# One kernel, four conditioned layers: all engines in a new order from batch 6 on, and two residuals on other engines

## The chip, the cores and the metric

The kernel runs on one core of one Trainium2 chip. The time is the device time of one execution in microseconds. Before the change it is 86.64 us (median of 3 runs, 86.17 to 86.69).

## The reference

Eight batches of x (256 tokens by 256 features, float32) pass through four layers, each with a residual. The weights of layers 0, 2 and 3 and the kind of mask of layer 1 are chosen per batch by an index.

```
x = x + (x @ W0[i0] + b0[i0])                                  # layer 0
s = tanh(x @ W1 + b1) @ v                                      # layer 1: one score per token
p = softmax(where(mask[i1], s, -1e30))                         #   mask: prefix, suffix, or all but the token itself
x = x + (p @ x) / count(mask)
x = x + (x @ W2[i2].T + b2[i2])                                # layer 2
z = relu(x @ Wd[i3] + bd[i3])                                  # layer 3
y = x + z @ Wu[i3] + bu[i3]
x = x + (y - mean(y)) / sqrt(var(y) + 1e-5) * g[i3] + b[i3]
```

## The kernel before

All inputs come in by DMA, one tile of weights per batch and layer, from the queues of SyncE and ScalarE. The work on one batch is a chain of some twenty steps, and the eight batches are run as a software pipeline: each engine has its list of steps written out by hand, in a loop over b in which it works on batches b, b-1, b-2 and b-3 in turn, followed by a hand-written tail. An engine takes its list strictly in order, and semaphores tie the lists together. LAST is 7. The loops of TensorE (line 412), VectorE (592) and ScalarE (742) run over b = 0 to 6; then come the tails from lines 432, 620 and 759. GpSimd's list ends at lines 882 to 897. SyncE stores the outputs in order of batch.

The steps of one batch b, in order, with line numbers:

- TensorE l0 (304), VectorE x1 (457): layer 0.
- TensorE token_block (310), two halves: the scores' hidden values and, with the identity added into the weights, x + x@W2.T as v. VectorE score_bias (463), ScalarE score_tanh (667), VectorE score_sums (468), ScalarE copy_v (671).
- TensorE score_rows (321), into the bank that adapter_down also uses; VectorE block_maxima and row_maxima (474, 484); ScalarE key_exps, row_exps, other_exps (675 to 687).
- TensorE key_sum_rows (331): a matmul with ones, into the bank ps_p0 that pool also writes. VectorE row_sums, row_sums_inverse, row_denominators, normalise_weights, normalise_probs (490 to 510).
- TensorE transpose_probs (337), ScalarE copy_probs (692), TensorE pool (348), ScalarE own_rows (696), VectorE x3 (515): layers 1 and 2 are then done; x3 is feature-major.
- TensorE adapter_down (360), VectorE bottleneck_bias (523), ScalarE bottleneck_relu (703).
- TensorE x3_to_tm (370): x3 transposed to token-major into ps_y. This bank is free once y_normalise of the batch before has read it. ps_y then holds x3, which has to be read for the last residual before adapter_up (396) adds z @ Wu onto it.
- That reading is done in two ways. For batches 0 to 4 ScalarE's copy_x3 (707) copies it to x3_tm, adapter_up waits for the copy, and GpSimd's output_residual (826) adds the bias row: x3c. For batches 5 and 6 (DRAIN is 5) VectorE's residual (553) does both in one pass from ps_y, and adapter_up waits for that. Batch 7 has banks of its own and needs neither.
- VectorE y_stats, y_mean_var, y_var_eps (527 to 537), GpSimd y_rstd (832), VectorE y_shift (575), ScalarE y_normalise (711), GpSimd scale and output_sum (840, 845), SyncE store (242).
- Batches 6 and 7 end otherwise: VectorE's centre (560) and vector_out (564) make the output from ps_y, rstd and x3c. vector_out(6) waits for rstd(6). For batch 7 statistics, rstd and output go by halves of 128 tokens.

Of the kernel before, what the change touches and what calls it, by code (L numbers as in the profile page):

```python
# [7 lines left out]
ALU = mybir.AluOpType  # L8
# [33 lines left out]
EPS = 1e-5  # L42
WARMUP = 12
LAST = BATCHES - 1

DRAIN = LAST - 2


def build(nc, x_first, xT, w0, w2, w3, rows, ids, out):
    with ExitStack() as ctx:  # L50
# [11 lines left out]
        def sem(name):  # L62
            return ctx.enter_context(nc.semaphore(name))
# [19 lines left out]
        gc_sb = each("gc_sb", [P, 2 * DIM])  # L83
# [118 lines left out]
        probt_ready = sem("probt_ready")  # L202
        z_ready = sem("z_ready")
        x3tm_ready = sem("x3tm_ready")
        residual_ready = sem("residual_ready")
        ntm_ready = sem("ntm_ready")

        x3c_ready = sem("x3c_ready")
# [4 lines left out]
        def all_of(b, per_batch=1):  # L213

            return (b + 1) * per_batch
# [82 lines left out]
        def _(pe):  # L298
# [31 lines left out]

            def key_sum_rows(b):
                pe.wait_ge(ekey_ready, all_of(b))
                if b > 1:
                    pe.wait_ge(x3fm_ready, all_of(b - 2, TB * CH))
                nc.tensor.matmul(key_sums, ones[:, :], prob_t[b][:, 0:TB, P], start=True, stop=True).then_inc(ksum_done, 1)

# [58 lines left out]

            def adapter_up(b):
                pe.wait_ge(z_ready, all_of(b))
                if b < DRAIN:
                    pe.wait_ge(x3tm_ready, all_of(b))
                elif b < LAST:  # L400
                    pe.wait_ge(residual_ready, all_of(b - DRAIN))
                for s in range(TB):
                    nc.tensor.matmul(y_blocks[b][s], z_fm[b][:, s * P:(s + 1) * P], wt_sb[b][:, WU:WU + DIM],  # L403
                                     start=False, stop=True, skip_group_check=True).then_inc(up_done, 1)
# [7 lines left out]
            for b in range(LAST):  # L412
                B, C, D = 0 <= b - 1, 0 <= b - 2, 0 <= b - 3
                token_block(b, 0)
                if D:
                    adapter_up(b - 3)
                if C:
                    key_sum_rows(b - 1)
                    pool(b - 2)
                token_block(b, 1)  # L420
                if b == 1:
                    key_sum_rows(0)
                if C:
                    adapter_down(b - 2)
                if b + 2 < BATCHES:
                    l0(b + 2)
                if B:
                    transpose_probs(b - 1)
                if C:
                    x3_to_tm(b - 2)  # L430
                score_rows(b)
            adapter_up(LAST - 3)
            key_sum_rows(LAST - 1)
            pool(LAST - 2)
            token_block(LAST, 0)
            token_block(LAST, 1)
            adapter_down(LAST - 2)
            x3_to_tm(LAST - 2)
            score_rows(LAST)
# [2 lines left out]
            key_sum_rows(LAST)  # L442
            pool(LAST - 1)
            adapter_down(LAST - 1)
            x3_to_tm(LAST - 1)
            transpose_probs(LAST)
            adapter_up(LAST - 1)
            pool(LAST)
            adapter_down(LAST)
            x3_to_tm(LAST)  # L450
            last_residual_to_tm()
# [4 lines left out]
        def _(dve):  # L456
# [93 lines left out]
                dve.wait_ge(meanvar_ready, TB * LAST + s + 1)  # L550
                nc.vector.tensor_scalar(veps[LAST][:, s:s + 1], meanvar[LAST][:, s, 1:2], EPS, None, ALU.add).then_inc(veps_ready, 1)

            def residual(b):
                dve.wait_ge(gc_in[b], 16)
                dve.wait_ge(x3t_done, all_of(b))
                nc.vector.tensor_tensor(x3c[b][:, :, :], ps_y[:, :].rearrange("p (s d) -> p s d", s=TB),
                                        gc_sb[b][:, DIM:2 * DIM].rearrange("p (o d) -> p o d", o=1).to_broadcast([P, TB, DIM]),
                                        ALU.add).then_inc(residual_ready, 1)

            def centre(b, s):  # L560
                nc.vector.scalar_tensor_tensor(centred[b][:, s, :], y_blocks[b][s], meanvar[b][:, s, 0:1],  # L561
                                               gc_sb[b][:, 0:DIM], ALU.subtract, ALU.mult).then_inc(centred_ready, 1)
# [1 line left out]
            def vector_out(b, s):  # L564
                dve.wait_ge(centred_ready, TB * (b - LAST + 1) + s + 1)
                dve.wait_ge(rstd_ready, all_of(b) + (s if b == LAST else 0))
                if b == LAST:
                    dve.wait_ge(last_residual_done, 1)
                else:
                    dve.wait_ge(residual_ready, all_of(b - DRAIN))  # L570
                nc.vector.scalar_tensor_tensor(out_dve[b][:, s, :], centred[b][:, s, :], rstd[b][:, s:s + 1],  # L571
                                               residual_last[:, s * DIM:(s + 1) * DIM] if b == LAST else x3c[b][:, s, :],
                                               ALU.mult, ALU.add).then_inc(vector_out_ready, 1)
# [15 lines left out]
            x1(0)  # L589
            x1(1)  # L590
            dve.wait_ge(ident_ps_ready, 1)
            for b in range(LAST):
                B, C, D = 0 <= b - 1, 0 <= b - 2, 0 <= b - 3
                if D:
                    y_stats(b - 3)
                    y_mean_var(b - 3)
                    y_var_eps(b - 3)
                if C:
                    x3(b - 2)
                if B:  # L600
                    row_sums(b - 1)
                    row_sums_inverse(b - 1)
                if D:
                    y_shift(b - 3)
                if B:
                    row_denominators(b - 1)
                    normalise_weights(b - 1)
                score_bias(b)
                if B:
                    normalise_probs(b - 1)  # L610
                if C:
                    bottleneck_bias(b - 2)
                score_sums(b)
                if b + 2 < BATCHES:
                    x1(b + 2)
                block_maxima(b)
                row_maxima(b)
                if b == 0:
                    bias_rows()
            y_stats(LAST - 3)  # L620
            y_mean_var(LAST - 3)
            y_var_eps(LAST - 3)
            x3(LAST - 2)
            y_shift(LAST - 3)
            row_sums(LAST - 1)
            row_sums_inverse(LAST - 1)
            row_denominators(LAST - 1)
            normalise_weights(LAST - 1)
            score_bias(LAST)
            normalise_probs(LAST - 1)  # L630
            score_sums(LAST)
            bottleneck_bias(LAST - 2)
            residual(LAST - 2)
            block_maxima(LAST)
            row_maxima(LAST)
            y_stats(LAST - 2)
            y_mean_var(LAST - 2)
            y_var_eps(LAST - 2)
            x3(LAST - 1)
            y_shift(LAST - 2)  # L640
            row_sums(LAST)
            row_sums_inverse(LAST)
            row_denominators(LAST)
            normalise_weights(LAST)
            normalise_probs(LAST)
            bottleneck_bias(LAST - 1)
            residual(LAST - 1)
            y_stats(LAST - 1)
            y_mean_var(LAST - 1)
            y_var_eps(LAST - 1)  # L650
            x3(LAST)
            for s in range(TB):
                centre(LAST - 1, s)
            bottleneck_bias(LAST)
            for s in range(TB):
                vector_out(LAST - 1, s)
            for s in range(TB):
# [8 lines left out]
        def _(act):  # L666
# [72 lines left out]
            act.wait_ge(ident_ready, 1)  # L739
            nc.scalar.activation(table_warm[:, :], ones[:, 0:1], ACT.Exp)  # L740

            for b in range(LAST):
                B, C, D = 0 <= b - 1, 0 <= b - 2, 0 <= b - 3
                if C:
                    own_rows(b - 2)
                score_tanh(b)
                if D:
                    y_normalise(b - 3)
                if C:
                    bottleneck_relu(b - 2)  # L750
                copy_v(b)
                if B:
                    copy_probs(b - 1)
                if C:
                    copy_x3(b - 2)
                key_exps(b)
                row_exps(b)
                other_exps(b)
            own_rows(LAST - 2)
            y_normalise(LAST - 3)  # L760
            score_tanh(LAST)
            bottleneck_relu(LAST - 2)
# [15 lines left out]
        def _(pool):  # L778
# [64 lines left out]
                    nc.gpsimd.tensor_tensor(scaled[b][:, s, :], n_tm[b][:, s, :], gc_sb[b][:, 0:DIM], ALU.mult).then_inc(scaled_ready, 1)  # L843

            def output_sum(b):
                if b < DRAIN:
                    pool.wait_ge(x3c_ready, all_of(b, TB))
                else:
                    pool.wait_ge(residual_ready, all_of(b - DRAIN))
                if b >= 3:  # L850
                    pool.wait_ge(stored[b % 3], 16 * (b // 3))
                for s in range(TB):
                    pool.wait_ge(scaled_ready, TB * b + s + 1)
                    nc.gpsimd.tensor_tensor(out_tm[b][:, s, :], scaled[b][:, s, :], x3c[b][:, s, :], ALU.add).then_inc(out_ready, 1)  # L854
# [33 lines left out]
                output_residual(b - 2)  # L888
            y_rstd(LAST - 3)
            scale(LAST - 3)  # L890
            y_rstd(LAST - 2)
            output_sum(LAST - 3)
            y_rstd(LAST - 1)
            scale(LAST - 2)
            output_sum(LAST - 2)
            last_rstd(0)
            last_rstd(1)

# [37 lines left out]
```

## Time and profile before

| | |
|---|---|
| median of 3 runs | 86.64 us |
| the profiled execution | 86.26 us |
| its span, first to last instruction | 84.5 us |
| TensorE busy | 73.6 us, 87% of the span |
| VectorE busy | 57.9 us, 69% |
| ScalarE busy | 42.4 us, 50% |
| GpSimd busy | 42.3 us, 50% |
| mean granted clock of TensorE | 0.982 |

Rows are in microseconds from the start of the span. In a timeline each line is a start, a duration, the engine, the line of the kernel, the operation, what it writes and reads, and how many instructions are merged; in brackets stands how long the engine was idle before it and whose end it waited for. PE is TensorE, DVE VectorE, ACT ScalarE, POOL GpSimd. In the chain of waits each piece is a start, a duration and the work that the end of the program hung on at that time.

### The profile page before, as it was taken

How to read it: one execution, taken by the hardware profiler on the slowest of the kernel's cores; microseconds unless marked ns; L12 is line 12 of the kernel's file. 1: busy time of each engine (PE TensorE's matmuls, PEld its weight loads, DVE VectorE, ACT ScalarE, POOL GpSimd, SP SyncE). 2: the span in 40 equal slices, each digit the busy share in tenths (PEclk: the TensorE clock that was granted, in tenths of full speed). 3: DMA queues.
4: the chain of work that ended last, by engine and by line, in shares of the span. 5: the costliest groups of instructions: out<-in, count | busy, mean ns of one | idle time of the engine just before them, and what ended most of it. 6: DMA issues, size and time to landing. Idle time of an engine off the chain costs nothing.

```text
span 84.5 us, 1614 instructions
## 1 busy us (share of the span) xinstructions
PE 73.6 (87%) x384; PEld 58.8 (70%) x384; DVE 57.9 (69%) x268; ACT 42.4 (50%) x131; POOL 42.3 (50%) x94
## 2 busy tenths in 40 slices
PE   4999999997999999999999999987699956759900
PEld 4998877765869778986889688944587744647600
DVE  0100535869397789679867978793799899379990
ACT  0000064536806772975598378819866894442000
POOL 6420417543100565897398439646965036019820
PEclk9999999999999999999999999999999999999975
DMA  0888899997999999972003000300030000300072
GB/s 0 246 256 209 262 343 406 393 390 209 246 266 246 390 405 398 388 282 89 0 8 124 0 0 0 124 4 0 0 124 0 0 0 8 124 0 0 0 274 98
DMA packets 7098, 13.34 MB, mean 158 GB/s; under 512 B 802, under 2 KB 1058, under 8 KB 7090
## 3 DMA queue, kind: packets, MB, share of 16 engines
q1 hardware_dynamic: 5776, 10.73, 37.6%
q10 hardware_dynamic: 1314, 2.52, 8.9%
q8 instruction: 3, 0.05, 0.3%
q14 instruction: 5, 0.04, 0.1%
HBM read 11.13 MB, written 2.11 MB: 157 GB/s over the span
## 4 chain that ended last, share of the span: by engine, by line
PE 48%; DVE 18%; SPq 12%; DMA 7%; issue 6%; ACT 5%; POOL 1%; DVEq 0%
PE ps_v L317 14%; PE ps_l L306 8%; PE ps_y L403 7%; DMA wt_sb<-w_dram 7%; PE ps_p L356 6%; PE ps_sd L366 6%; SPq L219 4%; DVE x_fm L519 3%; PE ps_y L377 3%; DVE stats L530 3%; SPq L228 3%; ACT n_tm L714 2%; DVE out_dve L571 2%; DVE centred L561 2%; SPq L246 2%
## 5 line engine op out<-in xcount | busy, mean ns | idle before, releaser
L317 PE MATMUL ps_v<-wt_sb,x_fm 128*128 128x320 f32 x64 | 19.5, 435 | 0.3 <-POOL wt_sb L818 0.3
L317 PEld LDWEIGHTS ps_v<-wt_sb,x_fm 128*128 128x128 f32 x64 | 11.2, 190 | 3.7 <-POOL wt_sb L818 0.5
L843 POOL TENSOR_TENSOR scaled<-n_tm,gc_sb 128x256 f32<-128x256 f32 x12 | 8.5, 730 | 7.7 <-ACT n_tm L714 7.7
L306 PE MATMUL ps_l<-x_fm,w_sb 128*128 128x256 f32 x48 | 11.4, 381 | 0.0
L366 PE MATMUL ps_sd<-x_fm,wt_sb 128*128 128x257 f32 x32 | 9.0, 403 | 2.0 <-DVE x_fm L519 2.0
L834 POOL TENSOR_TENSOR rstd<-veps,half_neg 128x2 f32<-128x2 f32 x7 | 4.9, 702 | 11.1 <-DVE veps L539 11.1
L830 POOL TENSOR_TENSOR x3c<-x_tm,gc_sb 128x256 f32<-128x256 f32 x10 | 7.1, 729 | 6.5 <-ACT x_tm L709 6.5
L519 DVE SCALAR_TENSOR_TENSOR x_fm<-ps_t,ps_p,own 128x128 f32<-128x128 f32 x32 | 9.2, 349 | 1.4 <-ACT own L700 1.4
L306 PEld LDWEIGHTS ps_l<-x_fm,w_sb 128*128 128x128 f32 x48 | 9.0, 190 | 1.3
L818 POOL TENSOR_TENSOR wt_sb<-wt_sb,ident 128x256 f32<-128x256 f32 x8 | 5.8, 726 | 7.7 <-DMA wt_sb<-w_dram 7.7
L356 PE MATMUL ps_p<-prob_t,v_tm 128*128 128x129 f32 x64 | 9.0, 284 | 0.0
L854 POOL TENSOR_TENSOR out_tm<-scaled,x3c 128x256 f32<-128x256 f32 x12 | 8.8, 758 | 0.0
L366 PEld LDWEIGHTS ps_sd<-x_fm,wt_sb 128*128 128x128 f32 x32 | 4.9, 188 | 5.5 <-issue 4.1
L403 PE MATMUL ps_y<-wt_sb,z_fm 128*128 128x256 f32 x28 | 7.4, 386 | 1.5 <-ACT x_tm L709 0.8
L700 ACT ACTIVATE own<-ps_p,shift 128x256 f32<-128x256 f32 x16 | 6.8, 471 | 2.4 <-PE ps_p L356 1.9
L356 PEld LDWEIGHTS ps_p<-prob_t,v_tm 128*128 128x128 f32 x64 | 7.9, 192 | 0.1
L669 ACT ACTIVATE ps_v<-pre 128x128 f32<-128x128 f32 x8 | 2.2, 281 | 10.9 <-DVE pre L465 10.8
L530 DVE BATCH_NORM_STATS2 stats<-ps_y 128x6 f32<-128x256 f32 x14 | 5.3, 423 | 3.3 <-PE ps_y L403 3.3
L684 ACT ACTIVATE prob<-nmasked,nmax 128x128 f32<-128x128 f32 x16 | 6.3, 394 | 2.0 <-DVE nmax L487 2.0
L460 DVE SCALAR_TENSOR_TENSOR x_fm<-ps_l,w_sb,x_fm 128x256 f32<-128x256 f32 x12 | 5.3, 480 | 2.9 <-PE ps_l L306 2.9
L403 PEld LDWEIGHTS ps_y<-wt_sb,z_fm 128*128 128x128 f32 x28 | 5.1, 189 | 3.2 <-issue 1.4
L740 ACT ACT_TABLE_LOAD x1 | 1.3, 1283 | 11.3 <-issue 11.3
(86 smaller groups left out, 137.5 us busy)
## 6 DMA issues: line engine op xcount, KB each, us to landing
wt_sb<-w_dram SPq DMA_DIRECT2D x8, 257.5 KB, 6.3
w_sb<-w_dram SPq DMA_DIRECT2D x8, 257.0 KB, 5.3
gc_sb<-table_dram SPq DMA_DIRECT2D x8, 256.0 KB, 6.9
wt_sb<-w_dram SPq DMA_DIRECT2D x5, 321.0 KB, 5.5
out_dram<-out_tm SPq DMA_DIRECT2D x6, 256.0 KB, 2.0
x_fm<-xT_dram ACTq DMA_DIRECT2D x4, 256.0 KB, 5.0
wt_sb<-w_dram ACTq DMA_DIRECT2D x3, 321.0 KB, 5.7
x_fm<-xT_dram SPq DMA_DIRECT2D x3, 256.0 KB, 5.8
```

The lines of the kernel that those rows point to most:

```text
L306: mm = nc.tensor.matmul(l0_bank[b][:, m * SEQ:(m + 1) * SEQ], w0_sb[b][:, k * DIM + m * P:k * DIM + (m + 1) * P], x0_fm[b][:, k, :], start ...
L317: mm = nc.tensor.matmul(ps_v[:, s * 512:s * 512 + V_COLS], x1_fm[b][:, k, s * P:(s + 1) * P], wt_sb[b][:, k * V_COLS:(k + 1) * V_COLS], st ...
L356: mm = nc.tensor.matmul(pooled[m][:, j, :], v_tm[b][:, j, m * P:(m + 1) * P], prob_t[b][:, j, 0:P + 1], start=True, stop=True)
L366: mm = nc.tensor.matmul(down, wt_sb[b][:, WD + k * BOT:WD + (k + 1) * BOT], x3_fm[b][:, k, :], start=(k == 0), stop=(k == CH - 1))
L403: nc.tensor.matmul(y_blocks[b][s], z_fm[b][:, s * P:(s + 1) * P], wt_sb[b][:, WU:WU + DIM], start=False, stop=True, skip_group_check=True) ...
L519: nc.vector.scalar_tensor_tensor(x3_fm[b][:, m, j * P:(j + 1) * P], weight_rows[:, j * P:(j + 1) * P], pooled[m][:, 1 - j, P:P + 1], own[b ...
L530: nc.vector.bn_stats(stats[b][:, s, :], y_blocks[b][s]).then_inc(stats_ready, 1)
L684: nc.scalar.activation(prob[b][:, j, :], nmasked[b][:, j, :], ACT.Exp, bias=nmax[b][:, j:j + 1], scale=-1.0, accum_out=psum_row[b][:, j:j ...
L700: nc.scalar.activation(own[b][:, m, :].rearrange("p (j n) -> p j n", j=TB), pooled[m][:, :, 0:P], ACT.Identity, bias=shift[b][:, m:m + 1]) ...
L830: nc.gpsimd.tensor_tensor(x3c[b][:, s, :], x3_tm[b][:, s, :], gc_sb[b][:, DIM:2 * DIM], ALU.add).then_inc(x3c_ready, 1)
L843: nc.gpsimd.tensor_tensor(scaled[b][:, s, :], n_tm[b][:, s, :], gc_sb[b][:, 0:DIM], ALU.mult).then_inc(scaled_ready, 1)
L854: nc.gpsimd.tensor_tensor(out_tm[b][:, s, :], scaled[b][:, s, :], x3c[b][:, s, :], ALU.add).then_inc(out_ready, 1)
```

## The change

The loops of VectorE and ScalarE end one iteration earlier, and iteration 6 and the tail of each are written out in a new order. On TensorE iteration 6 has score_rows and x3_to_tm ahead of transpose_probs(5), key_sum_rows(6) moves behind token_block(7) and waits there for x3(5), transpose_probs(7) goes ahead of x3_to_tm(6), and pool(7) ahead of adapter_up(6). residual(5) and residual(6) of VectorE go; copy_x3 of ScalarE and output_residual of GpSimd take their place, and adapter_up, output_sum and vector_out wait for those. GpSimd's tail has output_residual(5) and (6) in it, and y_rstd(6) behind output_sum(5).

```diff
 def key_sum_rows(b):
     pe.wait_ge(ekey_ready, all_of(b))
-    if b > 1:
+    if b == LAST - 1:
+        pe.wait_ge(x3fm_ready, all_of(b - 1, TB * CH))
+    elif b > 1:
 def adapter_up(b):
     pe.wait_ge(z_ready, all_of(b))
-    if b < DRAIN:
+    if b < LAST:
         pe.wait_ge(x3tm_ready, all_of(b))
-    elif b < LAST:
-        pe.wait_ge(residual_ready, all_of(b - DRAIN))
 # TensorE, in the loop
-                if B:
-                    transpose_probs(b - 1)
-                if C:
-                    x3_to_tm(b - 2)
-                score_rows(b)
+                if b == LAST - 1:
+                    x3_to_tm(b - 2)
+                    score_rows(b)
                     transpose_probs(b - 1)
...
 # TensorE, tail
             adapter_up(LAST - 3)
-            key_sum_rows(LAST - 1)
             pool(LAST - 2)
             token_block(LAST, 0)
             token_block(LAST, 1)
+            key_sum_rows(LAST - 1)
             adapter_down(LAST - 2)
...
             adapter_down(LAST - 1)
+            transpose_probs(LAST)
             x3_to_tm(LAST - 1)
-            transpose_probs(LAST)
+            pool(LAST)
             adapter_up(LAST - 1)
-            pool(LAST)
             adapter_down(LAST)
 # VectorE: the loop ends at b = 5; then
+            y_stats(LAST - 4)
+            y_mean_var(LAST - 4)
+            y_var_eps(LAST - 4)
+            x3(LAST - 3)
+            y_shift(LAST - 4)
+            score_bias(LAST - 1)
+            row_sums(LAST - 2)
+            row_sums_inverse(LAST - 2)
+            bottleneck_bias(LAST - 3)
+            row_denominators(LAST - 2)
+            normalise_weights(LAST - 2)
+            score_sums(LAST - 1)
+            normalise_probs(LAST - 2)
+            block_maxima(LAST - 1)
+            row_maxima(LAST - 1)
             y_stats(LAST - 3)
             y_mean_var(LAST - 3)
             y_var_eps(LAST - 3)
             x3(LAST - 2)
             y_shift(LAST - 3)
+            score_bias(LAST)
             row_sums(LAST - 1)
             row_sums_inverse(LAST - 1)
             row_denominators(LAST - 1)
             normalise_weights(LAST - 1)
-            score_bias(LAST)
+            bottleneck_bias(LAST - 2)
+            score_sums(LAST)
             normalise_probs(LAST - 1)
-            score_sums(LAST)
-            bottleneck_bias(LAST - 2)
-            residual(LAST - 2)
...
             x3(LAST - 1)
-            y_shift(LAST - 2)
             row_sums(LAST)
             row_sums_inverse(LAST)
+            y_shift(LAST - 2)
...
             bottleneck_bias(LAST - 1)
-            residual(LAST - 1)
+            x3(LAST)
             y_stats(LAST - 1)
             y_mean_var(LAST - 1)
             y_var_eps(LAST - 1)
-            x3(LAST)
+            bottleneck_bias(LAST)
             for s in range(TB):
                 centre(LAST - 1, s)
-            bottleneck_bias(LAST)
 # ScalarE: the loop ends at b = 5; then
+            own_rows(LAST - 3)
+            y_normalise(LAST - 4)
+            score_tanh(LAST - 1)
+            bottleneck_relu(LAST - 3)
+            copy_x3(LAST - 3)
+            copy_v(LAST - 1)
+            copy_probs(LAST - 2)
+            key_exps(LAST - 1)
+            row_exps(LAST - 1)
             own_rows(LAST - 2)
+            other_exps(LAST - 1)
             y_normalise(LAST - 3)
             score_tanh(LAST)
             bottleneck_relu(LAST - 2)
+            copy_x3(LAST - 2)
             copy_v(LAST)
...
             copy_probs(LAST)
+            copy_x3(LAST - 1)
             own_rows(LAST)
 # GpSimd, tail
             scale(LAST - 3)
+            output_residual(LAST - 2)
             y_rstd(LAST - 2)
             output_sum(LAST - 3)
+            scale(LAST - 2)
+            output_residual(LAST - 1)
+            output_sum(LAST - 2)
             y_rstd(LAST - 1)
-            scale(LAST - 2)
-            output_sum(LAST - 2)
             last_rstd(0)
```

## Rows read from the trace of the kernel before

**Rows 1.** The page, chain that ended last, by engine

```profile
PE 48%; DVE 18%; SPq 12%; DMA 7%; issue 6%; ACT 5%; POOL 1%; DVEq 0%
```

**Rows 2.** Stretches: length, busy (instructions) of PE, PEld, DVE, ACT, POOL, clock, DMA

```profile
69.80:76.20 6.40, 4.19 (x24) 3.11 (x24) 4.52 (x20) 2.73 (x6) 1.89 (x3) 1.00 0.13 44
...
80.30:84.50 4.20, 0.02 (x1) 0.00 (x0) 1.91 (x5) 0.00 (x0) 0.61 (x2) 0.64 0.52 187
```

**Rows 3.** Timeline of VectorE: x3(4), and the maxima of 6 and 7

```profile
54.81 1.15 DVE L519 SCALAR_TENSOR_TENSOR x_fm<-ps_t,ps_p,own 128x128 f32<-128x128 f32 x4
...
59.29 0.42 DVE L477 TENSOR_REDUCE nbmax<-ps_sd 128x2 f32<-128x256 f32 x1 [1.41 <-PE ps_sd L328]
...
66.39 0.41 DVE L477 TENSOR_REDUCE nbmax<-ps_l 128x2 f32<-128x256 f32 x1
```

**Rows 4.** Timeline of ScalarE, iteration 6

```profile
57.04 0.28 ACT L669 ACTIVATE ps_v<-pre 128x128 f32<-128x128 f32 x1 [1.88 <-DVE pre L465]
57.26 1.00 ACT L714 ACTIVATE n_tm<-ps_y,nmean,rstd 128x256 f32<-128x256 f32 x2
...
58.51 0.59 ACT L673 COPY v_tm<-ps_v 128x512 f32<-128x512 f32 x1
58.97 0.40 ACT L694 COPY prob_t<-ps_t 128x256 f32<-128x256 f32 x1
59.24 0.62 ACT L709 COPY x_tm<-ps_y 128x512 f32<-128x512 f32 x1
```

**Rows 5.** Timeline of TensorE: adapter_up(4), token_block(7)

```profile
60.00 1.10 PE L403 MATMUL ps_y<-wt_sb,z_fm 128*128 128x256 f32 x4 [0.82 <-ACT x_tm L709]
...
62.05 2.32 PE L317 MATMUL ps_v<-wt_sb,x_fm 128*128 128x320 f32 x8
```

**Rows 6.** Chain of waits (start, duration, work): x3(6) to adapter_up(6)

```profile
69.01 0.86 DVE x_fm L519 x3
...
70.52 1.03 ACT n_tm L714 x2
...
71.59 0.67 PE ps_y L377 x4
...
72.35 0.70 DVE x3c L556
...
73.19 1.12 PE ps_y L403 x4
```

**Rows 7.** Timelines of VectorE and ScalarE in the tail

```profile
71.26 0.61 DVE L512 SCALAR_TENSOR_TENSOR prob_n<-prob,ps_p 128x128 f32<-128x128 f32 x2
...
74.33 0.76 DVE L530 BATCH_NORM_STATS2 stats<-ps_y 128x6 f32<-128x256 f32 x2 [1.28 <-PE ps_y L403]
...
75.49 1.14 DVE L519 SCALAR_TENSOR_TENSOR x_fm<-ps_t,ps_p,own 128x128 f32<-128x128 f32 x4
76.54 0.86 DVE L561 SCALAR_TENSOR_TENSOR centred<-ps_y,meanvar,gc_sb 128x256 f32<-128x256 f32 x2
...
77.53 1.36 DVE L571 SCALAR_TENSOR_TENSOR out_dve<-centred,rstd,x3c 128x256 f32<-128x256 f32 x2
78.87 0.43 DVE L543 BATCH_NORM_STATS2 stats<-ps_v 128x6 f32<-128x256 f32 x1
...
74.84 0.86 ACT L700 ACTIVATE own<-ps_p,shift 128x256 f32<-128x256 f32 x2 [1.74 <-PE ps_p L356]
```

**Rows 8.** Timeline of GpSimd: output_sum(4), rstd(6), output_sum(5)

```profile
69.74 1.40 POOL L854 TENSOR_TENSOR out_tm<-scaled,x3c 128x256 f32<-128x256 f32 x2
75.66 0.70 POOL L834 TENSOR_TENSOR rstd<-veps,half_neg 128x2 f32<-128x2 f32 x1 [4.51 <-DVE veps L539]
...
77.70 1.77 POOL L854 TENSOR_TENSOR out_tm<-scaled,x3c 128x256 f32<-128x256 f32 x2
```

**Rows 9.** Durations by line (ns, min/median/max, first and last start): y_shift, vector_out(6)

```profile
L577 DVE SCALAR_TENSOR_TENSOR nmean<-meanvar,rstd x6: 149/150/423, 32.5 to 70.1; 128x2 f32<-128x2 f32 x6
...
L571 DVE SCALAR_TENSOR_TENSOR out_dve<-centred,rstd,x3c x2: 489/717/945, 77.5 to 77.9; 128x256 f32<-128x256 f32 x2
```

More of the change, by code:

```diff
@@ L44 @@
 LAST = BATCHES - 1
-DRAIN = LAST - 2
 def build(nc, x_first, xT, w0, w2, w3, rows, ids, out):
@@ L204, in build @@
         x3tm_ready = sem("x3tm_ready")
-        residual_ready = sem("residual_ready")
         ntm_ready = sem("ntm_ready")
@@ L426, in _ @@
                     l0(b + 2)
-                if B:
+                if b == LAST - 1:
+                    x3_to_tm(b - 2)
+                    score_rows(b)
                     transpose_probs(b - 1)
-                if C:
-                    x3_to_tm(b - 2)
-                score_rows(b)
+                else:
+                    if B:
+                        transpose_probs(b - 1)
+                    if C:
+                        x3_to_tm(b - 2)
+                    score_rows(b)
             adapter_up(LAST - 3)
-            key_sum_rows(LAST - 1)
             pool(LAST - 2)
@@ L551, in last_var_eps @@
                 nc.vector.tensor_scalar(veps[LAST][:, s:s + 1], meanvar[LAST][:, s, 1:2], EPS, None, ALU.add).then_inc(veps_ready, 1)
[L553 to L558, printed above, removed]
             def centre(b, s):
@@ L569, in vector_out @@
                 else:
-                    dve.wait_ge(residual_ready, all_of(b - DRAIN))
+                    dve.wait_ge(x3c_ready, all_of(b, TB))
                 nc.vector.scalar_tensor_tensor(out_dve[b][:, s, :], centred[b][:, s, :], rstd[b][:, s:s + 1],
@@ L591, in _ @@
             dve.wait_ge(ident_ps_ready, 1)
-            for b in range(LAST):
+            for b in range(LAST - 1):
                 B, C, D = 0 <= b - 1, 0 <= b - 2, 0 <= b - 3
@@ L740, in _ @@
             nc.scalar.activation(table_warm[:, :], ones[:, 0:1], ACT.Exp)
-            for b in range(LAST):
+            for b in range(LAST - 1):
                 B, C, D = 0 <= b - 1, 0 <= b - 2, 0 <= b - 3
@@ L845, in output_sum @@
             def output_sum(b):
[L846 to L849, printed above, removed]
+                pool.wait_ge(x3c_ready, all_of(b, TB))
                 if b >= 3:
```

## The prediction

> **What bounds the kernel now.** I read the chain of waits first. Over the whole span TensorE has 48% of it, VectorE 18%, ScalarE 5%, GpSimd 1% [rows 1]. That mean hides the last third, so I read the table of stretches next: TensorE is busy 4.19 of the 6.40 us from 69.80 on, at a granted clock of 1.00; from 80.30 on it is done [rows 2]. After batch 6 has entered the pipeline no engine is full; order and hand-offs set the end. Then I read the timelines of single engines from 54 us on, where the changed orders begin.
>
> The places to see are these. Batch 6's maxima start at 59.29, though x3(4) began at 54.81 [rows 3]: TensorE's score rows stand behind x3_to_tm(4), which waits for y_normalise(3), which ScalarE starts at 57.26 behind the tanh of batch 6 [rows 4]. adapter_up(4) starts at 60.00, after ScalarE's copy of x3(4), the last of three copies (58.51, 58.97, 59.24) [rows 4, 5]; token_block(7) follows at 62.05. In the tail one chain runs from x3(6) at 69.01 over y_normalise(5) 70.52, x3_to_tm(6) 71.59, VectorE's residual 72.35, and adapter_up(6) 73.19 [rows 6]; only then come pool(7), own_rows(7) at 74.84 and x3(7) at 75.49. From 75.49 VectorE works almost without a gap until batch 7's statistics at 78.87 and on to the end [rows 7].
>
> **The change, part by part.** All times below are those of the profiled execution.
>
> Iteration 6. y_shift(3) moves to right behind x3(4), whose row ends at 55.96, and the y_normalise(3) pair goes ahead of the tanh: it starts at about 56.05 and lasts 1.00, so x3_to_tm(4) can start near 57.1, 1.2 earlier. The tanh, 0.28, now follows it (57.0 to 57.25) instead of at 57.04: a loss of nothing much. The score sums, and the relu of 4, then end near 57.65; score rows start 57.7, the maxima of 6 at 58.1 instead of 59.29: 1.2 earlier. Here the new limit is the score sums. TensorE's transposes of the probabilities of 5 go behind the score rows and end at 58.65. copy_x3(4), 0.62, is now the first of the three copies and ends at 58.4, so adapter_up(4) starts at 58.6, when TensorE is free of the transposes, instead of 60.00 (1.4). What pays is the probabilities' copy: after copy_x3 and copy_v (0.59) it runs 58.75 to 59.15 (before it began 58.97, so its end comes only 0.2 earlier). pool(5) needs it, and would start at 59.5, when adapter_up(4) is through; so it isn't late. key_sum_rows(6) has left its place in front of pool(5). token_block(7) starts at 60.45 against 62.05: **lead 1.6 us**.
>
> Iteration 7. x3(5) starts when ScalarE's own_rows(5) (now ahead of other_exps(6)) has its first half, near 60.9. score_bias(7) now stands ahead of row_sums(6), and waits for token_block(7) to end: 60.45 + 2.32 = 62.8 [rows 5]. VectorE idles from 62.1 to 62.8, and the row sums, weights and probabilities of 6 are queued behind; the transposes of 6 wait for them. Before, this work lay beside the token blocks. Those five small steps take about 0.9 and the probabilities 0.61 [rows 7]; the score sums end near 64.3, the probabilities at 64.9, score rows and transposes of 6 are done at 65.3. key_sum_rows(6) waits for x3(5), which ends at 62.0, 0.8 before TensorE gets there: the added wait costs nothing, and adapter_down(5), queued behind it, needs x3(5) too. residual(5), 0.70 by the one of batch 6 [rows 6], leaves VectorE between the score sums and the maxima: these start at 64.85 against 66.39 [rows 3]. In its place ScalarE copies x3(5) (0.62, to 65.05) ahead of copy_v(7); adapter_up(5) starts at 65.1, as the transposes end. The statistics of 5 and x3(6) follow at about 67.5 for x3(6), against 69.01: **lead 1.5 us**, so nothing is won here, and 0.1 given back.
>
> Tail to x3(7). y_shift(5) now stands behind row_sums(7) and its inverse, 0.45 later relative to x3(6). Before, n_tm began 1.5 after x3(6) (70.52 - 69.01); now 67.45 + 1.5 + 0.45 = 69.4. Add the pair's 1.03, TensorE's four transposes 0.7 (71.15), copy_x3(6) 0.62 (71.8), and the first half of own_rows(7), 0.45: x3(7) starts at 72.25. transpose_probs(7) now stands ahead of x3_to_tm(6) and is over at 70.65, as the probabilities of 7 end near 70.2 (71.26 + 0.61 before); their copy, 0.40, ends near 71.1, and pool(7) has its first half by 71.7, just in time. The stretch from x3(6) to x3(7) takes 4.8 against 6.48 (75.49 - 69.01): **1.7 us won**, because pool(7) no longer waits for residual(6) and adapter_up(6). Lead 3.2.
>
> Given back. The statistics of 6 (74.33 to 75.49, 1.16 with mean and epsilon) stood before x3(7), in the shadow of pool(7); now they stand behind it, on VectorE's full queue. From x3(7) to batch 7's statistics: x3 1.05, statistics 1.16, zbias(7) 0.1, centre 0.9, vector_out 0.9, sum 4.1, against 78.87 - 75.49 = 3.4 [rows 7]. The 0.9 for vector_out is a choice: its row shows 1.36, of instructions of 489 and 945 ns, the longer one beside output_sum(5) on GpSimd; bounds 0.9 and 1.36. I take the lower, since GpSimd has nothing else to do once vector_out may start. **0.7 given back**. Batch 7's statistics then start at 76.35 instead of 78.87: 2.5 earlier. adapter_up(7) doesn't limit: its zbias is ready at 74.7, the relu at 75.2, its first half by 75.8.
>
> GpSimd. output_residual(5) and (6) add four additions; its queue is then scale(4), residual(5) from 65.15, rstd(5) 67.6 to 68.3, output_sum(4), scale(5) to 71.2, residual(6) from 71.85 to 73.25, output_sum(5) to 74.6 (pairs of 1.40), and only then rstd(6), 0.70, to 75.35 [rows 8]. VectorE reaches vector_out(6) at 75.5, so the two arrive together: cost 0 by the sum, 0 to 0.5 by its uncertainty. Before, rstd(6) stood ahead of scale(5). SyncE's stores of 4 and 5 go out earlier and stay ahead of the two last ones; the work after 78.87 is unchanged.
>
> In the profile y_shift takes 149 or 150 ns but once 423 ns, at 70.06 beside GpSimd's output_sum(4) [rows 8, 9]. In the new order it meets the same pair, so I keep 0.27 of it in the 1.5 above. The Trainium skill (SBUF — State Buffer, Who interferes with whom) says that a VectorE instruction with two SBUF inputs and a GpSimd one that reads SBUF exclude each other for a whole instruction. By that rule y_shift(5) could wait out a GpSimd addition of 0.70 us, and y_normalise(5) would start up to 0.45 later than I sum; the time would be up to 0.45 longer. The trace's 423 ns is less than a whole addition, and it decides.
>
> **Sum.** Leads 1.6 - 0.1 + 1.7 - 0.7 = 2.5. Profiled execution 86.26 (span 84.5): 83.75. The median of the runs, 86.64, lies 0.38 above it: 84.1.
>
> **The rivals.**
> GpSimd binds: rstd(6) stands behind two pairs of additions that wait for copy_x3(6). If that copy or GpSimd's pairs come 0.5 to 1.2 later, so does vector_out(6). For it: the arrival with no margin, and 907 ns additions occur (a pair of 1.77 beside vector_out). Against: nothing of VectorE's with a two-tile SBUF read stands beside them. Time 84.6 to 85.3.
> The early lead is lost: the tanh behind y_normalise, or score_bias(7) ahead of the row sums, eats iterations 6 and 7. For it: VectorE's new idle 0.7 and the 1.5 us queued behind it. Then the tail alone remains: 1.7 - 0.7 = 1.0, time 85.6; with GpSimd late as well, no change.
> Slower by TensorE's clock: the tail's TensorE work is sparse, and the granted clock fell to 0.64 in the last stretch, where TensorE was idle [rows 2]. If it fell to 1.2 GHz from x3(6) on, the transposes, pool, adapter_down and adapter_up on the path, some 4.5 us of it, would double: 84.1 + 4.5 = 88.6. It decides from about 2.5 us of such work on. Against: the clock held 1.00 at 4.19 busy of 6.40, and the new tail packs the same work closer.
> The change does nothing: the ends would have to hang on something outside these orders, and the chain is all inside them.
>
> **Numbers.** Forecast 0.60 (own range 83.4 to 84.7); GpSimd binds 0.14; lead lost 0.14, of which 0.05 is still over 1% faster; clock 0.09; no effect 0.03. A measurement here tells about 1% (0.87 us) from no change. Faster than 85.77: 0.60 + 0.14 + 0.05 = 0.79; within 0.09 + 0.03 = 0.12; slower 0.09. Leaving out the clock case and the upper part of the lost lead, the range is 83.2 to 86.2.
>
> **What would show it.** The maxima of 6 near 58.1; adapter_up(4) at 58.6; token_block(7) at 60.45; VectorE idle before score_bias(7) until 62.8; x3(6) at 67.5; x3(7) at 72.25 following own_rows(7); the statistics of 7 at 76.35, behind vector_out(6) instructions of about 490 ns each. Wrong if VectorE waits for rstd(6) over 0.3 us, if token_block(7) starts after 61.2, if pool(7) waits for ScalarE past 71.5, or if the clock shows under 1.00 before 77.

## The result and the profile after

The changed kernel takes 84.03 us (median of 6 runs, 83.76 to 85.2) against 86.56 us of the kernel before, timed beside it. The ratio is 0.9717, 95% interval 0.9685 to 0.975: 2.45 us (2.16 to 2.73). A second timing of the same kernel, told below, gave 0.9741 (0.97 to 0.9783), 2.24 us. In some executions of either kernel the granted clock falls for a few microseconds; a ratio leaves out those that are over 1.5% above the fastest of their kernel, a median counts all. The profiled execution took 83.76 us, its span 82.0 us.

The first fence is the timelines of the changed kernel: VectorE, then TensorE, ScalarE and GpSimd. Line numbers are its own: x3 is L521, y_shift L572, vector_out L566.

```profile
57.98 0.42 DVE L479 TENSOR_REDUCE nbmax<-ps_sd 128x2 f32<-128x256 f32 x1
...
62.43 0.29 DVE L467 TENSOR_TENSOR pre<-ps_v,first_sb 128x128 f32<-128x128 f32 x1 [0.69 <-PE ps_v L314]
...
67.18 1.14 DVE L521 SCALAR_TENSOR_TENSOR x_fm<-ps_t,ps_p,own 128x128 f32<-128x128 f32 x4
...
68.69 0.67 DVE L572 SCALAR_TENSOR_TENSOR nmean<-meanvar,rstd 128x2 f32<-128x2 f32 x1
...
72.43 1.15 DVE L521 SCALAR_TENSOR_TENSOR x_fm<-ps_t,ps_p,own 128x128 f32<-128x128 f32 x4 [2.21 <-ACT own L708]
...
75.60 0.88 DVE L566 SCALAR_TENSOR_TENSOR out_dve<-centred,rstd,x3c 128x256 f32<-128x256 f32 x2
76.39 0.43 DVE L545 BATCH_NORM_STATS2 stats<-ps_v 128x6 f32<-128x256 f32 x1
...
58.24 1.10 PE L400 MATMUL ps_y<-wt_sb,z_fm 128*128 128x256 f32 x4
...
60.07 2.32 PE L314 MATMUL ps_v<-wt_sb,x_fm 128*128 128x320 f32 x8
...
69.40 1.02 ACT L722 ACTIVATE n_tm<-ps_y,nmean,rstd 128x256 f32<-128x256 f32 x2 [1.50 <-DVE nmean L572]
...
71.92 0.86 ACT L708 ACTIVATE own<-ps_p,shift 128x256 f32<-128x256 f32 x2 [0.17 <-PE ps_p L355]
...
67.94 1.41 POOL L871 TENSOR_TENSOR out_tm<-scaled,x3c 128x256 f32<-128x256 f32 x2
...
73.26 1.42 POOL L871 TENSOR_TENSOR out_tm<-scaled,x3c 128x256 f32<-128x256 f32 x2
74.81 0.70 POOL L854 TENSOR_TENSOR rstd<-veps,half_neg 128x2 f32<-128x2 f32 x1
```

The events come in the order of the forecast. The maxima of 6 start at 57.98 [rows 3: 59.29], adapter_up(4) at 58.24 and token_block(7) at 60.07 [rows 5: 60.00, 62.05]. VectorE idles 0.69 before score_bias(7). x3(7) waits for own_rows(7), and follows x3(6) by 5.25 us instead of 6.48. vector_out(6) takes 0.88 instead of 1.36 [rows 7], with rstd(6) over at 75.51, just ahead of it.

The stretch from 69.80, by engine, and a part of the chain of waits in it (columns as in rows 2 and rows 6):

```profile
69.80:76.20 6.40, 6.17 (x36) 4.53 (x36) 4.10 (x17) 3.18 (x8) 4.90 (x7) 1.00 0.21 80
```

```profile
68.78 0.58 DVE nmean L572
...
69.78 0.40 PE ps_t L341 x2
...
70.65 0.48 PE ps_y L376 x4
71.13 0.71 PE ps_p L355 x4
...
71.92 0.48 ACT own L708
...
72.43 1.15 DVE x_fm L521 x4
```

TensorE is busy 6.17 of 6.40 us where it was 4.19 [rows 2]: the adapter's matmuls of 6 now lie beside own_rows(7) and x3(7). The chain runs from y_shift(5) through TensorE's transposes and pool(7), no longer through a residual and adapter_up(6).

**A common origin.** The code up to batch 5's row maxima is the same in all kernels here, but in the traces of this study those maxima start anywhere from 51.39 (changed kernel) to 52.06; the kernel before has 51.70. TensorE's first matmul of layer 0 already differs (6.26 against 6.57). So 0.31 of the 2.5 between the two spans is no effect of the change. The table counts from the start of batch 5's maxima. Measured so, two profiled executions of the changed kernel agree to 0.01.

| from the maxima of 5 (us) | maxima 6 | token_block(7) | maxima 7 | x3(6) | x3(7) | statistics 7 |
|---|---|---|---|---|---|---|
| before | 7.59 | 10.35 | 14.69 | 17.30 | 23.79 | 27.17 |
| changed | 6.59 | 8.68 | 13.17 | 15.79 | 21.04 | 25.00 |
| tail undone | 6.59 | 8.68 | 13.16 | 15.78 | 22.57 | 25.95 |
| iteration 6 undone | 7.60 | 10.14 | 14.62 | 17.25 | 22.50 | 26.47 |
| tail alone | 7.59 | 10.35 | 14.69 | 17.30 | 22.53 | 27.36 |
| residuals by VectorE | 6.59 | 8.69 | 13.62 | 16.23 | 21.47 | 25.43 |
| scalar shift | 6.59 | 8.68 | 13.17 | 15.79 | 20.68 | 24.65 |

The change is worth 2.17 us in this measure, inside both timings' intervals. What follows batch 7's first statistics has not moved: 3.4 us on VectorE and the last store.

### The profile page after: what moved, and what is told of

Same layout as the page of the kernel before. It is cut to its first block, busy times and chain, and to the rows that moved or that the text cites. A ratio compares the mean times of both kernels' runs of the same rounds, so it can differ in the third digit from the quotient of the medians.

```text
span 82.0 us, 1618 instructions
## 1 busy us (share of the span) xinstructions
PE 73.5 (90%) x384; PEld 58.4 (71%) x384; DVE 56.3 (69%) x266; ACT 43.1 (53%) x133; POOL 45.1 (55%) x98
## 4 chain that ended last, share of the span: by engine, by line
PE 65%; DVE 19%; ACT 9%; issue 3%; POOL 0%; DVEq 0%; ACTq 0%; POOLq 0%
PE ps_v L314 17%; PE ps_l L303 13%; PE ps_p L355 7%; PE ps_y L405 6%; PE ps_y L400 5%; PE ps_sd L365 5%; PE ps_y L376 4%; DVE x_fm L521 3%; DVE centred L556 2%; PE ps_y L303 2%; ACT prob L692 2%; PE ps_t L344 2%; PE ps_t L341 2%; DVE stats L532 2%; ACT own L708 2%
## 5 line engine op out<-in xcount | busy, mean ns | idle before, releaser
L850 POOL TENSOR_TENSOR x3c<-x_tm,gc_sb 128x256 f32<-128x256 f32 x14 | 9.9, 729 | 7.5 <-DMA gc_sb<-table_dram 6.1
L521 DVE SCALAR_TENSOR_TENSOR x_fm<-ps_t,ps_p,own 128x128 f32<-128x128 f32 x32 | 9.2, 349 | 3.6 <-ACT own L708 3.6
L722 ACT ACTIVATE n_tm<-ps_y,nmean,rstd 128x256 f32<-128x256 f32 x12 | 6.1, 556 | 3.0 <-DVE nmean L572 3.0
```

What stands on the lines that cost most here:

```text
L521: nc.vector.scalar_tensor_tensor(x3_fm[b][:, m, j * P:(j + 1) * P], weight_rows[:, j * P:(j + 1) * P], pooled[m][:, 1 - j, P:P + 1], own[b ...
L850: nc.gpsimd.tensor_tensor(x3c[b][:, s, :], x3_tm[b][:, s, :], gc_sb[b][:, DIM:2 * DIM], ALU.add).then_inc(x3c_ready, 1)
```

## The experiments

**Undoing the two halves.** First the tail: TensorE's and VectorE's order of batch 7 back, with copy_x3(6) ahead of copy_probs(7) to match.

```diff
-            transpose_probs(LAST)
             x3_to_tm(LAST - 1)
-            pool(LAST)
+            transpose_probs(LAST)
             adapter_up(LAST - 1)
+            pool(LAST)
...
-            x3(LAST)
             y_stats(LAST - 1)
             y_mean_var(LAST - 1)
             y_var_eps(LAST - 1)
+            x3(LAST)
```

> Batch 7's part of the tail goes back to the old order on TensorE and VectorE (pool(7) behind adapter_up(6), transpose_probs(7) behind x3_to_tm(6), x3(7) behind the statistics of 6, y_shift(5) ahead of the row sums); the new order of iterations 6 and 7 and the residuals by ScalarE and GpSimd stay. My theory: the tail order is worth what the changed kernel's trace shows of it, 1.24 won up to x3(7) less 0.58 given back, about 0.7 us; the sum of the prediction says 1.0. So 84.7 to 85.0, with x3(6) at the same place and x3(7) about 6.4 us after it instead of 5.25. Rival: the tail's gain comes from the residual's change of engine, not from the order; then 84.0 to 84.2.

Measured 85.0 us, ratio 0.985 (0.9808 to 0.9891). The rival fell: the tail's gain lies in the order. By the table 0.95 is lost, 0.3 more than the 0.66 by which the changed kernel's tail beats the one before. x3(7) is late by this 0.3 too, and VectorE's and GpSimd's timelines show one cause:

```profile
73.80 0.57 DVE L541 TENSOR_SCALAR veps<-meanvar 128x2 f32<-128x2 f32 x1
...
72.94 1.41 POOL L871 TENSOR_TENSOR out_tm<-scaled,x3c 128x256 f32<-128x256 f32 x2
```

y_var_eps(6), 0.17 elsewhere, takes 0.57 beside output_sum(5), and ends with it (74.37 and 74.35); x3(7) stands behind it. It started 0.17 into the pair's second addition, which began at 73.63. In the changed kernel output_sum(5) is over before y_var_eps(6).

Then iteration 6 on the three engines, with key_sum_rows(6) left behind token_block(7). ScalarE's part of it:

```diff
-            y_normalise(LAST - 4)
             score_tanh(LAST - 1)
+            y_normalise(LAST - 4)
             bottleneck_relu(LAST - 3)
-            copy_x3(LAST - 3)
             copy_v(LAST - 1)
             copy_probs(LAST - 2)
+            copy_x3(LAST - 3)
```

> The changed kernel with iteration 6 alone back in the old order on TensorE, VectorE and ScalarE (transposes of 5 first, tanh(6) ahead of y_normalise(3), copy_x3(4) last of the three copies, other_exps(6) ahead of own_rows(5)); key_sum_rows(6) stays behind token_block(7), and iteration 7 and the tail stay new. Theory: of the lead of 1.67 at token_block(7), moving key_sum_rows(6) is 0.35 to 0.4, the order of iteration 6 the other 1.3; all of it lasts to the end: 1.1 to 1.3 slower than the changed kernel, ratio to before 0.985 to 0.987. Rival: the lead is taken up by waits in iteration 7 and the order of 6 is worth 0.5 or less.

Measured 85.44 us, ratio 0.9879 (0.9842 to 0.9916), 1.2 above the changed kernel timed beside it, 1.47 by the table. With iteration 6 late, only 0.05 of the lead at x3(6) is left (17.30 - 17.25), so the new iteration 7 by itself wins next to nothing. What it is worth behind an early iteration 6 no run shows as a whole; of its parts, residual(5) off VectorE is worth 0.4 there (below).

**The tail by itself.** The same tail order put into the kernel before, its residuals by VectorE and GpSimd's list untouched.

```diff
+            transpose_probs(LAST)
             x3_to_tm(LAST - 1)
-            transpose_probs(LAST)
+            pool(LAST)
             adapter_up(LAST - 1)
-            pool(LAST)
...
             residual(LAST - 1)
+            x3(LAST)
             y_stats(LAST - 1)
             y_mean_var(LAST - 1)
             y_var_eps(LAST - 1)
-            x3(LAST)
```

> The kernel before with only the order of batch 7's tail changed on TensorE and VectorE; residuals by VectorE, iterations 6 and 7 as before. If the two parts add, this wins what the run with the tail undone loses: 0.7 (theory) to 1.0 (the prediction's sum), 85.6 to 85.9 beside 86.56 of the kernel before. Rival: the tail order pays only with the early lead or with the residual off VectorE, as x3(7) would stand behind residual(6) on VectorE; then 86.3 to 86.6.

Measured 86.39 us, ratio 1.0011 (0.9988 to 1.0035): nothing. The theory fell. x3(7) does come 1.26 earlier, and all of it is lost between x3(7) and the statistics of 7, 4.83 us instead of 3.38. VectorE's and GpSimd's timelines of this kernel:

```profile
77.20 1.75 DVE L571 SCALAR_TENSOR_TENSOR out_dve<-centred,rstd,x3c 128x256 f32<-128x256 f32 x2
...
77.07 1.59 POOL L843 TENSOR_TENSOR scaled<-n_tm,gc_sb 128x256 f32<-128x256 f32 x2
```

vector_out(6) runs beside scale(5) and takes 1.75 where the changed kernel has 0.88. The next kernel adds one thing to it:

```diff
-            y_rstd(LAST - 1)
             scale(LAST - 2)
             output_sum(LAST - 2)
+            y_rstd(LAST - 1)
```

> The kernel before with the new tail order on TensorE and VectorE as in the run with the tail alone, and GpSimd's tail too in the new order: scale(5) and output_sum(5) ahead of rstd(6). With the tail alone there was no gain: x3(7) came 1.26 earlier, but the two vector_out(6) instructions took 1.75 us beside GpSimd's scale(5) and output_sum(5), against 0.88 in the changed kernel. Theory: GpSimd's place in the order decides whether the tail pays; vector_out falls to 0.88 and the batch-7 statistics come 0.87 earlier: 85.4 to 85.6 beside 86.3 to 86.6. Rival: rstd(6) behind four additions comes late and vector_out waits for it; then no gain, 86.3.

Measured 85.64 us, ratio 0.9918 (0.9897 to 0.9938). In its profiled execution, in which the granted clock fell twice, vector_out(6) takes 0.88:

```profile
80.25 0.88 DVE L571 SCALAR_TENSOR_TENSOR out_dve<-centred,rstd,x3c 128x256 f32<-128x256 f32 x2
```

The tail order pays 0.7 us once GpSimd's additions stand ahead of rstd(6) and so out of vector_out's way.

**The same place in the changed kernel,** from two sides. rstd(6) ahead of output_sum(5):

```diff
-            output_sum(LAST - 2)
             y_rstd(LAST - 1)
+            output_sum(LAST - 2)
```

> The changed kernel with GpSimd's rstd(6) ahead of output_sum(5) instead of behind it. Theory: rstd(6) waits for veps(6) as before and comes no earlier than 75.5, since residual(6) ends 1.4 before; output_sum(5) then runs beside vector_out(6), which takes 1.4 to 1.75 instead of 0.88: 0.5 to 0.9 slower, 84.6 to 84.9. Rival one: the pair is not slowed, 84.0. Rival two: rstd(6) was late behind output_sum(5), and this is faster, 83.7.

Measured 85.06 us, ratio 0.9859 (0.9835 to 0.9882). VectorE's timeline, and the durations of that line in ns (min, median, max):

```profile
75.95 1.75 DVE L566 SCALAR_TENSOR_TENSOR out_dve<-centred,rstd,x3c 128x256 f32<-128x256 f32 x2
```

```profile
L566 DVE SCALAR_TENSOR_TENSOR out_dve<-centred,rstd,x3c x2: 883/912/941, 76.0 to 76.8; 128x256 f32<-128x256 f32 x2
```

Up to x3(7) the trace is the changed kernel's to 0.01; 0.87 is lost in vector_out alone. (The timings put the loss at 1.0 to 1.2, with intervals that reach down to it.) And one more addition ahead of rstd(6):

```diff
             output_sum(LAST - 2)
+            nc.gpsimd.tensor_tensor(spare[:, :], scaled[LAST - 2][:, 0, :], x3c[LAST - 2][:, 0, :], ALU.add)
             y_rstd(LAST - 1)
```

> The changed kernel with one more GpSimd addition of 128 x 256 (about 0.72 us, into a tile that nothing reads) between output_sum(5) and rstd(6). Theory: in the changed kernel rstd(6) ends at 75.51 and VectorE is free for vector_out(6) at 75.57, a tie; output_sum(5) ended at 74.68 and rstd waited until 74.81 for nothing but itself, so 0.6 to 0.7 of the addition reaches the end: about 84.7. Rival: GpSimd has slack there and the time stays at 84.0.

Measured 84.66 us, ratio 0.9813 (0.9782 to 0.9844).

```profile
76.62 0.88 DVE L567 SCALAR_TENSOR_TENSOR out_dve<-centred,rstd,x3c 128x256 f32<-128x256 f32 x2 [0.53 <-DVE centred L557]
...
75.15 0.73 POOL L915 TENSOR_TENSOR spare<-scaled,x3c 128x256 f32<-128x256 f32 x1
75.83 0.70 POOL L855 TENSOR_TENSOR rstd<-veps,half_neg 128x2 f32<-128x2 f32 x1
```

The bracket names centre, but centre had long ended; VectorE waits 0.53 for rstd(6), which ends at 76.53. Of an addition of 0.73, 0.51 reaches the end (from x3(7) to the statistics 4.47 against 3.96). GpSimd's margin in the changed kernel is the 0.2 that did not: 0.13 in which rstd(6) had to wait for y_var_eps(6) anyway (output_sum(5) over at 74.68, rstd(6) from 74.81), and 0.09 between its end, 75.51, and vector_out(6).

**The residual's engine.** VectorE's residual(5) and (6) back, in the new order; copies and GpSimd's additions for them out.

```diff
             normalise_probs(LAST - 1)
+            residual(LAST - 2)
             block_maxima(LAST)
...
             bottleneck_bias(LAST - 1)
+            residual(LAST - 1)
             x3(LAST)
```

> The changed kernel's orders, but the residuals of 5 and 6 by VectorE's single pass again, no copies by ScalarE and no additions by GpSimd for them. Theory: residual(5) pushes VectorE's maxima of 7 back by 0.6 (they start at 64.56 in the changed kernel) and with them ScalarE's exponentials, own_rows(6) and x3(6), though ScalarE is rid of a copy of 0.5; residual(6) falls into VectorE's idle 2.2 us before x3(7) and costs nothing. So 0.4 to 0.6 slower than the changed kernel, 84.4 to 84.6. Rival one: the order alone holds the gain and the engine is indifferent, 84.0. Rival two: ScalarE's copy is on the chain to own_rows(6) and VectorE's pass isn't, so this is faster by up to 0.5, 83.5.

Measured 84.7 us, ratio 0.9811 (0.9768 to 0.9855). The table has 0.45 at the maxima of 7 and 0.43 at the end; from x3(6) on it keeps step with the changed kernel. So residual(5) cost 0.4 us where it stood, and residual(6) nothing.

**The row sums of 6 in VectorE's idle 0.69.** key_sum_rows(6) ahead of pool(5) again, row sums ahead of score_bias(7).

```diff
             adapter_up(LAST - 3)
+            key_sum_rows(LAST - 1)
             pool(LAST - 2)
...
-            key_sum_rows(LAST - 1)
             adapter_down(LAST - 2)
...
-            score_bias(LAST)
             row_sums(LAST - 1)
             row_sums_inverse(LAST - 1)
             row_denominators(LAST - 1)
             normalise_weights(LAST - 1)
+            score_bias(LAST)
+            normalise_probs(LAST - 1)
+            score_sums(LAST)
             bottleneck_bias(LAST - 2)
-            score_sums(LAST)
-            normalise_probs(LAST - 1)
```

> The changed kernel with key_sum_rows(6) back ahead of pool(5) (its old wait, on x3(4)), and VectorE's row sums and weights of 6 ahead of score_bias(7), in the 0.69 us in which it idles there. Theory: the idle is not worth much, because bottleneck_bias(5) waits for adapter_down(5), which TensorE ends at about 63.5 in either order, and ScalarE's relu, two copies and exponentials behind it set own_rows(6): 0.0 to 0.2 faster, 83.8 to 84.0. Rival: the row sums queued behind score_bias(7) are on the chain to the transposes of 6 and pool(6), and taking them out wins the idle, 0.4 to 0.7: 83.4 to 83.6.

Measured 84.73 us, ratio 0.9802 (0.9741 to 0.9863). This interval overlaps that of the changed kernel's second timing, so the timings show no gain but no loss either. The trace shows a loss, which neither expected. TensorE's timeline has its start:

```profile
58.77 1.10 PE L398 MATMUL ps_y<-wt_sb,z_fm 128*128 128x256 f32 x4
59.81 0.38 PE L332 MATMUL ps_p<-prob_t,ones 128*128 128x2 f32 x2
60.05 1.14 PE L353 MATMUL ps_p<-prob_t,v_tm 128*128 128x129 f32 x8
61.03 2.32 PE L314 MATMUL ps_v<-wt_sb,x_fm 128*128 128x320 f32 x8
63.18 1.03 PE L363 MATMUL ps_sd<-x_fm,wt_sb 128*128 128x257 f32 x4
...
65.68 1.10 PE L398 MATMUL ps_y<-wt_sb,z_fm 128*128 128x256 f32 x4 [0.27 <-ACT x_tm L715]
```

Counted from its maxima of 5 (51.91), token_block(7) starts at 9.12, 0.44 later than in the changed kernel: a small matmul that waits for the key exponentials of 6 in front of pool(5) holds TensorE up. adapter_down(5) ends at 12.30 instead of 12.09. The rest of the loss is VectorE's order, in which bottleneck_bias(5) now stands behind score_sums(7). Its zbias, ScalarE's relu behind it, and the statistics of 5 in this run:

```profile
64.40 0.15 DVE L525 TENSOR_TENSOR zbias<-wt_sb,ps_sd 128x1 f32<-128x1 f32 x1
...
66.82 0.76 DVE L530 BATCH_NORM_STATS2 stats<-ps_y 128x6 f32<-128x256 f32 x2 [0.28 <-PE ps_y L398]
...
64.58 0.47 ACT L711 ACTIVATE z_fm<-ps_sd,zbias 128x256 f32<-128x256 f32 x1 [0.59 <-DVE zbias L525]
```

zbias starts at 12.49; in the changed kernel it starts at 63.52, which is 12.13. Of this 0.36, 0.21 is the later end of adapter_down(5), and the other 0.15 is score_sums(7) ahead of it. The relu, copy_x3(5), adapter_up(5), the statistics of 5 and x3(6) hang on it in turn: x3(6) starts at 16.14, 0.35 later. The maxima of 7 are at 13.17, where the changed kernel has them, though token_block(7) is late. So the run moved three things at once, and it does not tell what the idle 0.69 is worth. Moving key_sum_rows(6) away from pool(5) is worth the 0.44 at token_block(7) once iteration 6 is early; with iteration 6 late it is 0.21 (10.35 - 10.14).

**y_shift(5) beside GpSimd.** In the changed kernel's timeline it starts at 68.69 and ends at 69.36; output_sum(4), 67.94 and 1.41, ends at 69.35. In its place came two instructions, in which rstd is a per-partition scalar and no longer a second SBUF tensor:

```diff
...
+                    for s in range(TB):
+                        mm = nc.vector.tensor_scalar(nmean[b][:, s:s + 1], meanvar[b][:, s, 0:1], rstd[b][:, s:s + 1], -1.0, ALU.mult, ALU.mult)
+                    mm.then_inc(nmean_ready, 1)
```

> The changed kernel, but y_shift(5) is two tensor_scalar instructions with rstd as the per-partition scalar in place of one instruction with two tensors read from SBUF. In the changed kernel's trace it takes 0.67 us and ends together with GpSimd's pair of additions. Theory (it is held until GpSimd's addition ends because it reads two SBUF tensors): the pair takes about 0.33, as nbmax_o's pair does beside GpSimd's additions, and what follows comes 0.3 earlier: 83.7. Rival one: the scalar read is held as well; the pair takes 0.6 or more, 84.0. Rival two: y_shift isn't on the path that sets x3(7), since TensorE's pool(7) is; the pair is short and the time stays at 84.0.

Measured 83.85 us, ratio 0.9707 (0.9655 to 0.9758), too wide an interval to tell it from the changed kernel. Both were timed again, side by side:

> The changed kernel once more, as the measure for the three kernels timed beside it: ratio to the kernel before 0.970 to 0.974.

> y_shift(5) as two tensor_scalar instructions, timed against the changed kernel. In its first trace the pair took 0.31 us instead of 0.67 and the way from x3(6) to x3(7) was 4.89 instead of 5.25. Theory: the 0.36 stays to the end, 0.3 to 0.4 below the changed kernel. Rival: it is taken back on the way, by rstd(6) or by VectorE's queue; the same time.

84.16 us, ratio 0.9741, for the changed kernel; 83.73 us, ratio 0.9694 (0.9664 to 0.9724), for the scalar shift. The intervals overlap a little, but the traces agree with the difference: x3(7) and the statistics of 7 come 0.36 and 0.35 earlier. Durations of its line in ns:

```profile
L576 DVE TENSOR_SCALAR nmean<-meanvar,rstd x2: 196/200/205, 69.0 to 69.1; 128x1 f32<-128x1 f32 x2
```

The rival, that the 0.36 is taken back on the way, fell. Last, with it, copy_v(7) moved behind other_exps(7):

```diff
             copy_x3(LAST - 2)
-            copy_v(LAST)
             key_exps(LAST)
...
             other_exps(LAST)
+            copy_v(LAST)
```

> As the kernel with y_shift(5) in two scalar instructions, and ScalarE's copy_v(7) moved from ahead of key_exps(7) to behind other_exps(7). The chain of waits of the changed kernel runs over this copy (0.49) to own_rows(6) and x3(6). Theory: little of it is won, because VectorE's statistics of 5 end at 67.19, just when x3(6) starts (67.18), so only the second half of x3(6) could come earlier; 0 to 0.2 below the kernel with the scalar shift alone. Rival: the copy is on the chain alone and 0.4 is won; a second rival: x3_to_tm or pool(7), which need v(7), wait for the later copy, and it is slower.

Measured 83.9 us, ratio 0.9699 (0.9663 to 0.9736), no further gain. The copy was not what ScalarE's later work hung on. ScalarE's timeline of this kernel:

```profile
65.69 0.48 ACT L691 ACTIVATE prob_t<-nscore,nbmax 128x1 f32<-128x1 f32 x2 [0.35 <-DVE nbmax L479]
...
67.34 0.86 ACT L713 ACTIVATE own<-ps_p,shift 128x256 f32<-128x256 f32 x2
```

Counted from the maxima of 5 (52.06), key_exps(7) starts at 13.63, and in the changed kernel, with the copy ahead of it, at 13.64 (65.03): it waits for VectorE's maxima of 7, and the copy had filled that wait. own_rows(6) is at 15.28 in both. VectorE's timeline shows no idle before x3(6) either, from the statistics of 5 on, and x3(6) is at 15.79 as ever:

```profile
66.61 0.76 DVE L532 BATCH_NORM_STATS2 stats<-ps_y 128x6 f32<-128x256 f32 x2
67.41 0.25 DVE L537 BATCH_NORM_AGGREGATE meanvar<-stats 128x2 f32<-128x6 f32 x2
67.69 0.17 DVE L541 TENSOR_SCALAR veps<-meanvar 128x2 f32<-128x2 f32 x1
67.85 1.15 DVE L521 SCALAR_TENSOR_TENSOR x_fm<-ps_t,ps_p,own 128x128 f32<-128x128 f32 x4
```

## Why the prediction came out as it did

The time was forecast as 84.1 and is 84.03, closer than the steps were.

- **Iteration 6, lead 1.6: measured 1.67.** The maxima of 6 came 1.00 earlier, not 1.2. The score sums were named as the new limit; they were over by 57.3, and the score rows stood behind x3_to_tm(4) (0.66 us) on TensorE. adapter_up(4) came as forecast.
- **Iteration 7, lead 1.5 at x3(6): measured 1.51,** with the idle of VectorE (0.7 forecast, 0.69 found). Whether the row sums queued behind score_bias(7) cost something stays open, since the run that moved them ahead also delayed TensorE and bottleneck_bias(5).
- **x3(6) to x3(7), 1.7: measured 1.24. This step missed.** y_shift(5), kept at 0.42, took 0.67, and y_normalise(5) started 2.22 after x3(6) (69.40 - 67.18) instead of 1.95 (69.4 - 67.45): 0.27. The other 0.2 is pool(7), called "just in time". It starts when x3_to_tm(6) ends and gives its first half after 0.71 us (71.13 to 71.84), where 0.55 was taken; own_rows(7), which the sum started at the end of copy_x3(6), waits 0.17 for it. The reading behind the 0.42 was wrong: "less than a whole addition, and it decides". The instruction of rows 9 began at 70.06, in the middle of an addition that had started at 69.74, and ended at 70.48, about when that addition did (half of the pair of 1.40 in rows 8). So it was held to the end of an addition of which only a part was left; it set no limit to the wait. The Trainium skill's rule (SBUF — State Buffer, Who interferes with whom) gave the later start of y_normalise(5) that the sum refused; the trace agrees with it, as y_shift(5) ended at 69.36 with the addition at 69.35, and the scalar form, which removes the second tensor, wins 0.36.
- **Given back 0.7: measured 0.58** (3.96 - 3.38). vector_out at its lower bound of 0.9 was right (0.88), for the reason given: with rstd(6) first, one pair of additions stands beside it and it takes 1.75, more than the upper bound of 1.36.
- **GpSimd ties with VectorE:** right; the margin is 0.2. That GpSimd's order decides whether the tail pays at all was not seen: it was costed as a risk, while without it the 1.26 won up to x3(7) is lost whole, as in the kernel with the tail alone.
- **The sum:** 1.67 - 0.16 + 1.24 - 0.58 = 2.17, not 2.5; with 2.17 the forecast would have been 84.5. The profiled executions differ by 2.5 because the changed one started its layers 0.31 earlier. That the median fell on 84.1 is luck in part; the timings allow 2.2 as well as 2.5.
- **The clock rival** did not decide: the granted clock of the changed kernel is 1.00 up to 78. But it fell in the profiled execution of the early sums (stretches of 1 us, columns as in rows 2):

```profile
70.00:71.00 1.00, 0.35 (x2) 0.19 (x2) 0.97 (x6) 0.73 (x2) 0.31 (x2) 1.00 0.00 0
71.00:72.00 1.00, 0.97 (x6) 0.92 (x6) 0.10 (x2) 0.86 (x3) 1.00 (x2) 0.57 0.70 262
72.00:73.00 1.00, 1.00 (x6) 0.99 (x5) 0.00 (x0) 0.52 (x2) 0.32 (x1) 0.50 0.00 0
```

TensorE was busy 0.35 of the microsecond from 70; soon after 71 the granted clock is 0.50, 1.2 GHz, until about 74.5. x3(6) to x3(7) then takes 6.03 instead of about 5.25: 0.8, from a fall of some 3 us; the rival's 4.5 had it last through the tail. Why it fell is not shown: the changed kernel's TensorE idles as long at the same places (0.93 before adapter_down(6), 0.70 before transpose_probs(7)) at a clock of 1.00. Nor does it take the new tail: the kernel with the tail order and GpSimd's place in it shows 0.50 from 61 to 63 as well, in iterations that are still in the old order.

What stays open: y_var_eps and y_shift were seen held beside GpSimd's additions, but which of VectorE's one-tensor instructions are held was not tried one by one. The scalar form of y_shift changed the operation and the shape (128 x 1) together with the second tensor, and no run takes these apart.

## What to carry to other kernels

Cost a new order by walking each engine's list with the durations of the trace, and say at each hand-off which of the arriving engines comes last; that held to 0.2 us over two iterations. When an order brings GpSimd's two-tensor work and VectorE's two-tensor work into the same microseconds, price the overlap: here a small VectorE instruction waited to the end of GpSimd's addition, and one of 128 x 256 took 0.4 us longer. Move the GpSimd work ahead, or give VectorE a per-partition scalar in place of the second tensor. Compare traces from a common instruction in the unchanged part, not from the start of the span.

## What the runs showed of the hardware

- VectorE instructions with two tensors in SBUF beside GpSimd additions: 128 x 256 takes 883 to 945 ns instead of 480; 128 x 2 takes up to 669 instead of 149 and ends with the addition. GpSimd is slowed as well, a pair beside vector_out taking 1.59 to 1.77 us instead of 1.41. A tensor_scalar of 128 x 2 with a constant, which has one tensor in SBUF, took 0.57 us instead of 0.17; two of 128 x 1 with the scalar in SBUF took 196 to 205 ns each beside the same additions.
- TensorE's granted clock fell to 0.50 for some 3 us in the profiled execution of the early sums, after two idles of 0.92 and 0.70 us; in the changed kernel's execution idles of 0.93 and 0.70 us left it at 1.00.
